# Ternary weights of a macaron block: the product of mark and signed scale moved from GpSimd to TensorE and VectorE

## The diff under test

The mark (a bf16 comparison on VectorE) and the product on GpSimd go. In their place TensorE writes 2|w| - scale into the chunk's sum bank, by two bf16 matmuls with plus and minus identity (`excess`), and VectorE makes the weight in one pass from PSUM, (excess > 0) * signed scale, written as fp32r (`ternary`). The sum banks become 3, and a bank is written again only when the weight of three chunks before is made. The two halves of the turned input share one bank, so that `xh` and `xl` take one pass of 512 columns each instead of two of 256. Scale and signed scale of chunk 0 move ahead of the layer norm's statistics; the casts to `ident_r` move behind the mean square. Filler matmuls go from 8 to 5 after the first six, and the order on TensorE changes.

```diff
@@ -60,8 +60,9 @@
 ON_ACT = [(0, 0), (1, 0), (1, 1)]
 
 
-SUM_BANK = (0, 1)
-TURN_BANK, H_BANK, Y_BANK, SSQ_BANK = (2, 3), (4, 5, 6, 7), (2, 4), 3
+SUM_BANK = (0, 1, 3)
+NSUM = len(SUM_BANK)
+TURN_BANK, H_BANK, Y_BANK, SSQ_BANK = 2, (4, 5, 6, 7), (2, 5), 4
 ROWS_BANK = 0
 XT_BANK, K_BANK, V_BANK, Q_BANK = (0, 1), 4, 5, (6, 7)
 RSTD_BANK = 3
@@ -190,7 +193,7 @@
 
         def inputs_psum(ph, k):
 
-            return ps[:, TURN_BANK[k], 0:S] if ph == 0 else ps[:, XN_BANK[k], 0:S]
+            return ps[:, TURN_BANK, S * k:S * k + S] if ph == 0 else ps[:, XN_BANK[k], 0:S]
 
         def high_on_act(ph):
 
@@ -210,17 +213,26 @@
                 e.wait_ge(abs_done, c + 1)
                 if c == 0:
                     e.wait_ge(group_ones_made, 3)
-                if c >= 2:
-                    e.wait_ge(scale_done, c - 1)
-                e.matmul(ps[:, SUM_BANK[c % 2], :], group_ones[:], w_abs2[:, c, :],
+                if c >= NSUM:
+                    e.wait_ge(tern_done, c - NSUM + 1)
+                e.matmul(ps[:, SUM_BANK[c % NSUM], :], group_ones[:], w_abs2[:, c, :],
                          start=True, stop=True).then_inc(sum_done, 1)
 
-            def turn(n, banks):
+            def excess(c):
+
+                if c == 0:
+                    e.wait_ge(plus_minus_made, 2)
+                e.wait_ge(scale_done, c + 1)
+                e.matmul(ps[:, SUM_BANK[c % NSUM], :], plus_minus[:, 0, :], w_abs2[:, c, :], start=True, stop=False)
+                e.matmul(ps[:, SUM_BANK[c % NSUM], :], plus_minus[:, 1, :], w_scale[:, c, :],
+                         start=False, stop=True).then_inc(excess_done, 1)
+
+            def turn(n, target):
 
                 for t in range(NT):
                     e.wait_ge(ln_sem[n]["xn_done"], t + 1)
                     for k in range(KD):
-                        mm = e.transpose(ps[:, banks[k], P * t:P * t + P], xn[:, t, P * k:P * k + P], ident[:])
+                        mm = e.transpose(target(k)[:, P * t:P * t + P], xn[:, t, P * k:P * k + P], ident[:])
                         if t == NT - 1:
                             mm.then_inc(ln_sem[n]["turned"], 1)
 
@@ -240,6 +252,8 @@
             def project_pair(ph, pair):
                 s = ffn_sem[ph]
                 e.wait_ge(s["ul_done"], pair + 1)
+                if pair == 0:
+                    e.wait_ge(s["relu_done"], 2)
                 if ph == 0:
                     e.wait_ge(tern_done, NPAIR + pair + 1)
                 for t in range(NT):
@@ -295,35 +309,42 @@
             e.wait_ge(filler_made, 1)
             keep_busy(6, H_BANK[3])
             group_sums(0)
-            keep_busy(3, H_BANK[3])
+            keep_busy(2, H_BANK[3])
             group_sums(1)
+            excess(0)
+            keep_busy(1, H_BANK[3])
             e.wait_ge(ident_made, 2)
-            turn(0, TURN_BANK)
+            turn(0, lambda k: inputs_psum(0, k))
             group_sums(2)
-            keep_busy(1, H_BANK[3])
+            excess(1)
+            keep_busy(2, H_BANK[3])
             group_sums(3)
-            keep_busy(3, H_BANK[3])
             hidden_pair(0, 0)
+            excess(2)
             group_sums(4)
-            keep_busy(1, H_BANK[3])
             hidden_pair(0, 1)
+            excess(3)
             group_sums(5)
-            sum_squares(0)
             hidden_pair(0, 2)
+            excess(4)
             group_sums(6)
             hidden_pair(0, 3)
+            excess(5)
+            sum_squares(0)
+            group_sums(7)
+            excess(6)
             sum_squares(1)
-            group_sums(7)
             project_pair(0, 0)
+            excess(7)
+            project_pair(0, 1)
             sum_squares(2)
-            project_pair(0, 1)
             sum_squares(3)
             project_pair(0, 2)
             project_pair(0, 3)
 
 
             keep_busy(10, H_BANK[3])
-            turn(1, XT_BANK)
+            turn(1, lambda k: ps[:, XT_BANK[k], 0:S])
 
             e.wait_ge(ln_sem[1]["rstd_done"], 1)
             for t in range(NT):
@@ -547,9 +568,13 @@
                 e.activation(halves(w_sign[:, c, :]), chunk_in(c), ACT.Sign).then_inc(sign_done, 1)
 
             def inputs_high(ph):
+                if ph == 0:
+                    e.wait_ge(ln_sem[0]["turned"], KD)
+                    e.activation(xh[:], halves(ps[:, TURN_BANK, :]), ACT.Copy).then_inc(ffn_sem[0]["xh_done"], KD)
+                    return
                 for k in range(KD):
-                    e.wait_ge(a["xn_done"] if ph else ln_sem[0]["turned"], k + 1)
-                    e.activation(xh[:, k, :], inputs_psum(ph, k), ACT.Copy).then_inc(ffn_sem[ph]["xh_done"], 1)
+                    e.wait_ge(a["xn_done"], k + 1)
+                    e.activation(xh[:, k, :], inputs_psum(1, k), ACT.Copy).then_inc(ffn_sem[1]["xh_done"], 1)
 
             def hidden_pair(ph, pair):
                 s = ffn_sem[ph]
@@ -691,19 +716,30 @@
             def weight_scales(c):
 
                 e.wait_ge(sum_done, c + 1)
-                e.tensor_scalar(w_scale[:, c, :], ps[:, SUM_BANK[c % 2], :], 0.5 / WG, SCALE_MIN, ALU.mult,
+                e.tensor_scalar(w_scale[:, c, :], ps[:, SUM_BANK[c % NSUM], :], 0.5 / WG, SCALE_MIN, ALU.mult,
                                 ALU.max).then_inc(scale_done, 1)
 
-            def ternary_parts(c):
+            def signed_scales(c):
 
                 e.wait_ge(scale_done, c + 1)
                 e.wait_ge(sign_done, c + 1)
-                e.tensor_tensor(w_mark[:, c, :], w_abs2[:, c, :], w_scale[:, c, :], ALU.is_gt).then_inc(mark_done, 1)
                 e.tensor_tensor(w_signed[:, c, :], w_scale[:, c, :], w_sign[:, c, :],
                                 ALU.mult).then_inc(signed_done, 1)
 
+            def ternary(c):
+
+                e.wait_ge(excess_done, c + 1)
+                e.wait_ge(signed_done, c + 1)
+                e.scalar_tensor_tensor(chunk_out(c), halves(ps[:, SUM_BANK[c % NSUM], :]), 0.0, halves(w_signed[:, c, :]),
+                                       ALU.is_gt, ALU.mult).then_inc(tern_done, 1)
+
             def inputs_low(ph):
                 s = ffn_sem[ph]
+                if ph == 0:
+                    e.wait_ge(s["xh_done"], KD)
+                    e.tensor_tensor(xl[:], halves(ps[:, TURN_BANK, :]), xh[:].bitcast(F32),
+                                    ALU.subtract).then_inc(s["xl_done"], KD)
+                    return
                 for k in range(KD):
                     e.wait_ge(s["xh_done"], k + 1)
                     e.tensor_tensor(xl[:, k, :], inputs_psum(ph, k), xh[:, k, :].bitcast(F32),
@@ -774,31 +810,44 @@
                                   by_query[:, :, :, i].unsqueeze(2).to_broadcast([P, HKV, 2, HD])).then_inc(sel_made, 1)
             e.tensor_copy(sel_k[:].rearrange("p j (c r) -> p j c r", c=P // QUAD),
                           by_key.unsqueeze(2).to_broadcast([P, HKV, P // QUAD, QUAD])).then_inc(sel_made, 1)
-            for t in range(NT):
-                e.tensor_copy(ident_r[:, t, :], ident[:]).then_inc(dve_const, 1)
+            e.tensor_copy(plus_minus[:, 0, :], ident[:]).then_inc(plus_minus_made, 1)
+            e.tensor_scalar(plus_minus[:, 1, :], ident[:], -1.0, None, ALU.mult).then_inc(plus_minus_made, 1)
+            weight_scales(0)
+            signed_scales(0)
             e.wait_ge(x_in, 16)
             for t in range(NT):
                 stats(0, t)
             moments(0)
             centre(0, [x[:, t, :] for t in range(NT)])
-            weight_scales(0)
-            ternary_parts(0)
+            weight_scales(1)
+            signed_scales(1)
+            ternary(0)
             least_squares(0)
-            weight_scales(1)
-            ternary_parts(1)
+            weight_scales(2)
+            signed_scales(2)
             inputs_low(0)
-            for c in range(2, 6):
-                weight_scales(c)
-                ternary_parts(c)
+            ternary(1)
+            for c in range(2, 4):
+                weight_scales(c + 1)
+                signed_scales(c + 1)
+                ternary(c)
+            weight_scales(5)
+            signed_scales(5)
+            hidden_low(0, 0)
+            ternary(4)
             weight_scales(6)
-            hidden_low(0, 0)
-            ternary_parts(6)
+            signed_scales(6)
             hidden_low(0, 1)
+            ternary(5)
             weight_scales(7)
-            ternary_parts(7)
+            signed_scales(7)
+            ternary(6)
             hidden_low(0, 2)
+            ternary(7)
             hidden_low(0, 3)
             mean_square(0)
+            for t in range(NT):
+                e.tensor_copy(ident_r[:, t, :], ident[:]).then_inc(dve_const, 1)
             for t in range(NT):
                 update(0, t)
             for t in range(NT):
@@ -932,12 +981,6 @@
                 e.wait_ge(ln_sem[n]["eps_done"], 1)
                 e.tensor_tensor(rstd[:], var_eps[:], neg_half[:], ALU.pow).then_inc(ln_sem[n]["rstd_done"], 1)
 
```

(18 more changed lines are left out.)

## The computation

```python
def ternary_weight(w, group_size=64):
    wg = w.astype(bfloat16).reshape(-1, group_size)
    scale = clip(mean(abs(wg), axis=-1, keepdims=True), 1e-08, None)
    q = clip(round(wg / scale), -1.0, 1.0)          # sign(w) where |w| > scale/2, else 0
    return (q * scale).reshape(w.shape)

def ffn(x):                                         # W_fc 1024x256, W_proj 256x1024
    h = square(relu(x @ ternary_weight(W_fc).T))
    return rms_norm(h) @ ternary_weight(W_proj).T

x = x + 0.5 * ffn(layernorm(x))
x = x + attention(layernorm(x))                     # 16 query heads, 4 key/value heads, width 16, rope
x = x + 0.5 * ffn(layernorm(x))
```

## Baseline

| | us |
|---|---|
| device time, median of 3 runs (lowest to highest) | 81.94 (81.81 to 82.63) |
| profiled execution, its own time | 81.46 |
| span of its slowest core (all cores 77.4 to 79.7) | 79.7 |
| busy over the span: PE, DVE, ACT, POOL | 66.2, 54.9, 41.6, 17.8 |
| VectorE busy from 10 to 25 us, of 15 | 14.8 |
| TensorE busy from 10 to 25 us, of 15 | 13.2 |
| `ul` passes of the first block, in order (the last two together) | 1.32, 0.68, 2.25 |
| granted TensorE clock in every stretch up to 40 us | 1.00 |

### One profiled run, no edit

One profiled execution on the slowest core, in us unless ns is written; L12 is line 12 of the kernel. 1 busy time (PEld: TensorE's weight loads), 2 busy tenths in 40 slices (PEclk: granted clock), 3 DMA queues, 4 the chain that ended last, 5 costly groups with the idle time before them and its releaser, 6 DMA issues.

```text
span 79.7 us, 1290 instructions; the slowest of 8 cores (77.4 to 79.7 us)
## 1 busy us (share of the span) xinstructions
PE 66.2 (83%) x463; PEld 50.1 (63%) x463; DVE 54.9 (69%) x141; ACT 41.6 (52%) x84; POOL 17.8 (22%) x24
## 2 busy tenths in 40 slices
PE   2914999997399999988769999999999999998700
PEld 1202538995399637857549969687646799976600
DVE  4957999999999596999897665834112407996220
ACT  4208996999991001035618865746621348972100
POOL 5700165666377303044600000000000000000300
PEclk9999999999999999999999999999999999999995
DMA  0899999500000000000000000000000000000022
GB/s 3 223 143 306 330 294 308 202 0 0 4 8 0 0 0 0 0 0 0 0 4 0 8 0 0 0 0 0 0 0 0 8 0 0 0 0 0 0 71 69
DMA packets 2022, 3.95 MB, mean 50 GB/s; under 512 B 224, under 2 KB 480, under 8 KB 2016
## 3 DMA queue, kind: packets, MB, share of 16 engines
q1 hardware_dynamic: 1872, 3.61, 15.6%
q10 hardware_dynamic: 144, 0.26, 1.3%
HBM read 3.60 MB, written 0.26 MB: 49 GB/s over the span
## 4 chain that ended last, share of the span: by engine, by line
issue 53%; DVE 27%; DMA 7%; POOL 4%; PE 2%; ACT 1%; POOLq 1%; DVEq 1%
DMA x<-hidden 7%; DVE prob L694 6%; DVE w_signed L702 3%; DVE ul L721 2%; DVE prob L701 2%; DVE bn L660 2%; DVE x L752 2%; DVE table L878 2%; DVE swapped L814 1%; ACT hi L617 1%; POOL rot_s L969 1%; POOLq L75 1%; DVE xl L709 1%; POOL rot L976 1%; POOL lo L978 1%
## 5 line engine op out<-in xcount | busy, mean ns | idle before, releaser
L938 POOL TENSOR_TENSOR w<-prob,w_signed 128x512 fp32r<-128x512 bf16 x8 | 9.9, 1238 | 12.2 <-DVE w_signed L702 12.2
L604 ACT ACTIVATE prob<-ps 128x512 f32<-128x512 f32 x16 | 8.9, 596 | 5.3 <-PE ps L425 5.3
L206 PE MATMUL ps<-filler 128*128 128x512 bf16 x27 | 9.9, 501 | 1.5 <-DVE filler L755 1.5
L858 DVE TENSOR_REDUCE nmax<-ps 128x2 fp32r<-128x512 f32 x16 | 10.1, 684 | 1.2 <-PE ps L399 1.1
L248 PE MATMUL ps<-w,uh 128*128 128x256 f32 x32 | 8.5, 300 | 2.0 <-DVE ul L721 2.0
L943 POOL TENSOR_TENSOR gain<-ms,neg_half 128x2 f32<-128x2 f32 x2 | 1.4, 705 | 36.1 <-DVE ms L736 35.0
L236 PE MATMUL ps<-xh,w 128*128 128x256 f32 x32 | 8.3, 339 | 0.0
L248 PEld LDWEIGHTS ps<-w,uh 128*128 128x128 f32 x32 | 6.0, 188 | 2.9 <-DVE ul L721 2.5
L248 PE MATMUL ps<-w,ul 128*128 128x256 f32 x32 | 7.8, 278 | 0.0
L399 PE MATMUL ps<-k_st,q_st 128*128 128x512 f32 x16 | 6.4, 419 | 1.2 <-DVE nmax L858 1.0
L721 DVE TENSOR_TENSOR ul<-u,uh 128x512 fp32r<-128x512 f32 x8 | 7.0, 887 | 0.4
(11 more groups left out here) (111 smaller groups left out, 139.3 us busy)
## 6 DMA issues: line engine op xcount, KB each, us to landing
wfc<-w_fc SPq DMA_DIRECT2D x4, 256.0 KB, 6.1
wproj<-w_proj SPq DMA_DIRECT2D x4, 256.0 KB, 8.0
rope_sb<-rope SPq DMA_DIRECT2D x1, 512.0 KB, 9.4
wqkv<-w_qkv SPq DMA_DIRECT2D x1, 448.0 KB, 8.9
x<-hidden ACTq DMA_DIRECT2D x1, 256.0 KB, 5.7
wo<-w_o SPq DMA_DIRECT2D x1, 256.0 KB, 9.6
y<-x SPq DMA_DIRECT2D x2, 128.0 KB, 2.9
```

What stands on the lines that cost most here:

```text
L206: e.matmul(ps[:, bank, :], filler[:, 0:P], filler[:], start=True, stop=True, skip_group_check=True)
L604: e.activation(prob[:, :, w, :], halves(ps[:, ST_BANK[w % NST], :]), ACT.Exp, scale=HD ** -0.5).then_inc(a["exp_done"], 1)
L858: e.tensor_reduce(nmax[:, hp, t, :], halves(ps[:, MAX_BANK[m % NMAX], :]), AX.X, ALU.max, negate=True).then_inc(a["max_done"], 1)
L938: e.tensor_tensor(chunk_out(c), halves(w_mark[:, c, :]), halves(w_signed[:, c, :]), ALU.mult).then_inc(tern_done, 1)
```

## Timing with the edit

New time over old: 1.0105, so slower.

| | kernel before | changed kernel |
|---|---|---|
| device time, median of 20 runs each, us | 81.93 | 82.21 |
| ratio to before (95% interval) | | 1.0105 (1.0076 to 1.0134) |
| the same on the chip of the last two experiments, 12 runs of the changed kernel | | 1.0136 (1.0089 to 1.0182) |
| there, mean of all runs (23 and 12), us | 81.60 | 82.03 |
| of that the span of the slowest core, us | 79.74 | 79.83 |

The changed kernel is slower, by 0.4 us in the means of all runs (81.87 and 82.28 us in the 20 runs each, 81.60 and 82.03 on the chip of the last two experiments, either difference uncertain by 0.3 us) and by 1.0 to 1.4% in the ratios. The ratios are taken from fast runs alone, of which the kernel before has only 10 in 23 there and the changed kernel 12 in 12, so they come out larger than the medians and means of all runs.

The account below looks back on a forecast made before the run. VectorE was taken to bound the kernel up to the first residual update, with TensorE then closing the stage. The update moves 0.3 to 0.6 us later, nothing behind changes: 81.94 + 0.45 = 82.4 us, 8 times in 10 within 81.0 and 83.7.

Parts of the forecast that it names:

- VectorE bound the stage, and GpSimd stretched it: Up to the first residual update: VectorE almost without a gap; bf16 comparison 0.42 us alone, 0.95 us beside a GpSimd product.
- The new weight pass costs as much as the scale's pass: On VectorE: eight added float32 weight passes from PSUM, sized like the scale's 0.68 us, 5.4 us together.
- its own saving of 1.7 us: VectorE's work: comparisons and stretching removed, weight passes added, joined `xl` saving about 0.1 us; about 1.7 us less.
- The statistics now wait for the first sum: VectorE's start: statistics, begun at 6.48, wait for the first group sum ending at 7.59; idle 1.1 us lost.
- The last excess ends near 23.7 us, half a microsecond behind the last scale: On TensorE: the last excess needs the last scale, at about 23.2 us, and ends near 23.7 us.
- The rest of the tail: TensorE after the last excess: two squares blocks, three projections, each about 0.94 us, to 28.4 us; gain 0.35 us later.
- The rival: VectorE's saved 1.7 us arrives, under half lost to the later start; update 1 us earlier, 80.9 us; over 1% faster: 0.21.

Follow-up runs that it names:

- the last two experiments: The changed kernel timed again, 82.13 us, and the changed kernel without the squares of hidden pair 2, 81.04 us.

## Looking back

### Why the prediction was right, and where a term was too small

**The main cause.** The changed kernel is 0.4 us slower in the means of all runs and 0.9 us by the ratio (1.0105, interval 1.0076 to 1.0134). Inside the stage up to the first residual update this comes from two losses and a saving. VectorE starts 1.15 us later, because the layer norm's statistics now stand behind the first scale, and the tail behind VectorE's last scale, now TensorE's, grows by 0.92 us. The work that VectorE sheds up to that scale is worth only 1.20 us: 1.15 + 0.92 - 1.20 = 0.87 us, on a core where the first weights came at the same time in both profiles. That core is the kernel before at its best. Against another it is 0.6 us, and next to nothing against cores on which the kernel before ran its tail at the lower level of TensorE's clock (granted 0.60 to 0.66 from 22 to 26 us, where every core of the changed kernel has 1.00). Besides, about 0.4 us are lost outside the stage and outside the span of any core: the device time exceeds the span of the slowest core by 2.2 us instead of 1.8. The cause of that stays open.

Both losses of the stage were seen by themselves. Scale, mark and signed scale of the first chunk put ahead of the statistics in the kernel before cost 0.7 us (ratio 1.0085, 1.0037 to 1.0133). With 0.94 us of squares left out of the changed kernel, its tail fell from 6.24 to 5.34 us and its time from 82.13 to 81.04 us.

**The time and its side.** Forecast were 82.4 us, 81.0 to 83.7, and a first update 0.3 to 0.6 us later, with nothing changed behind it. Measured were 82.21 us and an update 0.87 us later on the core compared. Side and range held. That the time lies so close to the forecast is in part luck: the update's shift was sized too small for the core that it was worked out on, the 0.4 us outside the spans were put at nothing, and the lower clock of the old tail on some cores, which takes a part of the loss back, was not in the sum either.

**VectorE bound the stage, and GpSimd stretched it.** Right. Before, the bf16 comparison took 0.95 us beside a product and 0.42 alone, and the low parts averaged 1.08 us; after, every low part takes 0.68 us. With eight products put back on GpSimd into a tile nobody reads, the stage grew by 0.64 us in the trace (ratio 1.0148, 1.0070 to 1.0227, so the device time alone does not show it).

**The new weight pass costs as much as the scale's pass.** Right: 683 ns, from PSUM to fp32r, as the scale's 683 ns. The prediction put all of VectorE's passes at 18.6 us and the end of the last low part at 26.2 us, where it was; its own saving of 1.7 us with a start 1.1 us later would have put it at 25.7. The trace has about 18.2 us (7.63 to 25.8 on core 6, with the last low part at the spacing of 0.60 us).

**The statistics now wait for the first sum.** Right in mechanism and in size: VectorE begins at 7.63 us instead of 6.48. With the statistics put first again the kernel took 81.38 us and most of the loss was gone (ratio 1.0007, 0.9966 to 1.0048). In its trace one core gained 1.15 us and the others between 0.3 and -0.5 us; on six of these TensorE ran its early matmuls at half the pace and VectorE waited 0.45 to 0.98 us for them. So the size of this loss rests on the kernel before with the early scale alone.

**The last excess ends near 23.7 us, half a microsecond behind the last scale.** This term was mis-sized. It assumed that TensorE is free when the scale is ready. On core 6 the last scale runs from 22.33 to about 23.0 us, but the excess starts at 23.46 and ends at 24.1: TensorE is still in the squares of pair 1 and the first projection, because the 16 added matmuls of 0.22 us have put it behind. That wait is about 0.4 us. With the second matmul of each excess left out, the last excess started as soon as the scale was over, and first scale to update shrank from 20.93 to 20.31 us.

**The rest of the tail.** Two blocks of squares and three projections were put at 0.94 us each, 4.7 us. They take 4.6 us, and TensorE ends its projections at 28.5 us against 28.4 forecast. But the update waits for the gain. That was to come 0.35 us later and came 0.87 us later; 0.4 us of the difference is the late excess, and 0.1 us is that it starts 0.18 us behind the mean square instead of 0.08. The gain indeed follows the squares now, not the low parts: VectorE stands idle for 1.07 us before the mean square.

**The rival** was that over half of VectorE's saved work arrives. The work saved did come (1.20 us up to the last scale), but the later start took all but 0.05 us of it, and nothing was left for the longer tail.

**What stays open.** What takes 0.4 us more outside the cores' spans in every version of the changed kernel (2.2 us against 1.8) was not found. Nor was it counted how often the kernel before runs its tail at the lower clock; it is three cores of eight in its one profile. And with the statistics first the device time fell by 0.8 us, more than the one trace accounts for.

### What to carry to other kernels

When a product moves off an engine that nobody waits for onto two engines that run side by side without gaps, sum up both of them to the end of the stage, and look where the in-order queue of the second stands when its new input is ready: here 16 matmuls, each cheap, added a wait of 0.4 us and a longer tail. Moving the first link of a chain ahead of work whose input is there earlier costs idle time: here a start 1.15 us later cost 0.75 to 1.0 us by itself. And do not take the loss of one core for the loss of the kernel: compare several cores, and look at the time outside their spans, before a difference in one stage is called the measured one.

### What the runs showed of the hardware

A GpSimd product that starts just after a VectorE pass with two inputs from SBUF is itself the one held: 1.54 us instead of 1.16, while the VectorE pass kept 0.69 us. Even a pass over two columns can be held for 0.58 us (0.74 against 0.16) when the product came first. A pass with one input from PSUM and one from SBUF was not held.

In the kernel before TensorE waited 1.9 to 2.1 us for the first low part on six of its eight cores. On three of them its granted clock was 0.60 to 0.66 from 22 to 26 us afterwards, with matmuls of 256 columns 0.21 us apart, and the tail took 6.05 us; on the other three it stayed at 1.00, with 0.12 us and 5.32 us. The same wait can be followed by either.

TensorE's 512-column bf16 matmuls took 0.63 us, started 0.43 us apart, for a time before about 12 us, on core 6 before the change, on core 0 after it and on core 7 with the statistics first. On core 2 with the statistics first they took 0.38 us, 0.22 apart, from 5.67 us on. By 512 columns in 0.43 us the former is the lower of the two levels, 1.2 GHz. The length of the idle time ahead of the first sum does not tell the two apart: it was 2.8 to 3.6 us on the three slow cores and 1.5 us on the fast one, but a core of the changed kernel with 0.5 us and one with the statistics first and 1.5 us were slow as well. The granted clock reads 1.00 in both stretches on these cores, and 0.52 from 8 to 10 us on core 1 before the change, which ran at the same slow pace, so here the spacing of matmuls tells more than that column. The Trainium skill, TensorE: Matmul & The Clock Gate, Part 1, states spacings of 426.7 and 215.7 ns for this size at the two levels; the rows here agree.
